# Routing rows to experts by one-hot products on TensorE in place of indirect gathers

## What was changed

Rows no longer go through HBM. The normalised tokens are kept as a high and a low part (`zhl`; ScalarE makes the first, GpSimd the second), VectorE builds for each expert eight one-hot matrices of 128 x 320 (`hot_e`), and TensorE multiplies (`dispatch`). The slot table is needed by the scatters alone: it is made behind expert 0's up products, transposed in one row block, and turned back. `down(e - 1)` stands behind the first chunk of `up(e)`, and `take_y` follows in ScalarE. Some buffers move to shared room so that the new ones fit.

```diff
--- TensorE
+            keep_clock(4, 0)
             pe.wait_ge(mask_ready, 1)
...
-            def turn_rows(e):
-                pe.wait_ge(gathered[e % XG], 16 * len(SC) * (e // XG + 1))
...
-                for c, (s, m) in enumerate(SC):
-                    ins = pe.transpose(bank[6][:, s:s + m], xg[0:m, e % XG, c, :], ident[0:m, 0:m])
+            def dispatch(e):
+                pe.wait_ge(xgT_ready, e) if e else pe.wait_ge(ls_ready, 1)
+                pe.wait_ge(zl_ready, NB)
+                for i in range(NT):
+                    if e == 1 and i == NT // 2:
+                        turn_slots()
+                    pe.wait_ge(oh_ready, NT * e + i + 1)
+                    for n in range(2):
+                        ins = pe.matmul(bank[6][:, 0:CAP], zhl[:, n, i, :], oh[:, i, :],
+                                        start=(i == 0 and n == 0), stop=(i == NT - 1 and n == 1))
                 ins.then_inc(xgT_psum, 1)
...
             def up(e):
                 pe.wait_ge(xh_ready, e + 1)
                 pe.wait_ge(wl_pool, e + 1) if e < 2 else pe.wait_ge(wl_ready, NF * (e - 1))
...
-                    if c == 2 and e < NE - 1:
-
-                        turn_rows(e + 1)
-                        if e:
-                            down(e - 1, [0])
+                    if c == 1 and e > 1:
+                        down(e - 1)
+                    if c == 2 and 0 < e < NE - 1:
+                        dispatch(e + 1)
...
-            keep_clock(6, 2)
-            turn_rows(0)
-            for e in range(NE - 1):
-                up(e)
-                if e:
-                    down(e - 1, [1, 2])
-
-            down(NE - 2, range(NC))
-            up(NE - 1)
+            dispatch(0)
+            up(0)
+            slots()
+            dispatch(1)
+            down(0)
+            for e in range(1, NE):
+                up(e)
             down_last()
--- ScalarE
-                if 2 <= e < NE - 1:
-                    take_y(e - 2)
...
+                    if e >= 2 and c == 0:
+                        take_y(e - 1)
...
-                    if e < NE - 1 and c == 1:
+                    if e < NE - 1 and c == (1 if e else NF - 1):
                         take_xgT(e + 1)
--- VectorE
+            def hot_e(e, lo, hi):
+
+                if e:
+                    dve.wait_ge(xgT_psum, e)
+                for i in range(lo, hi):
+                    dve.tensor_scalar(oh[:, i, :], slot_no, place_e[:, i, e:e + 1], None, ALU.is_equal)\
+                        .then_inc(oh_ready, 1)
...
+            hot_e(0, 0, NT)
...
+                    if 1 <= e < ND - 1 and c < 2:
+                        hot_e(e + 1, 4 * c, 4 * c + 4)
                     dve.wait_ge(silu_e, n + 1)
...
-                    if e < NE - 1 and c == 1:
+                    if e < NE - 1 and c == (2 if 0 < e < ND - 1 else 1 if e else NF - 1):
                         split_xgT(e + 1)
--- GpSimd
-            pool.wait_ge(rows_out, 16 * NB)
-            for e in range(XG + 1):
-                gather(e)
             pool.wait_ge(out_init, 16 * NB)
             for e in range(NE):
                 scatter(e)
-                if e + XG + 1 < NE:
-                    gather(e + XG + 1)
```

More of the change, by code:

```diff
@@ L44 @@
 NC = len(SC)
-POOL_HOT = 2
 POOL_N = NB - 2
 WR = 3
-XG = 4
+ND = NE
 EPS = 1e-5
@@ L77, in build @@
     scale_rows = x.rearrange("b (j s) d -> (b j) s d", j=NJ)[:, 0, :]
-    z_rows = nc.dram_tensor("z_rows", (TOK, P), F32, kind="Internal").ap()
-    z_tok = z_rows.rearrange("(i p) d -> p i d", p=P)
     with ExitStack() as stack:
@@ L140, in build @@
         he = room[:, 0:2 * NF * CAP].rearrange("p (n c s) -> p n c s", n=2, c=NF)
-        xg = room[:, 2560:2560 + XG * 384].rearrange("p (n c d) -> p n c d", n=XG, c=3)
         ye = x1[:, 0:6, :].rearrange("p (n c) d -> p n c d", n=2)
@@ L171, in build @@
         tqc = sb("tqc", [P, NT, P])
-        qT = sb("qT", [P, TOK], F16)
+        quant_room = room[:, :].bitcast(F16)
+        hq = quant_room[:, 0:3 * TOK].rearrange("p (c t) -> p c t", c=3)
+        hu = quant_room[:, 3 * TOK:4 * TOK].rearrange("p (n t) -> p n t", n=2)
+        qT = quant_room[:, 4 * TOK:5 * TOK]
         ffn_room = probsT[:, :, :, :, :].rearrange("p n j t m -> p (n j t m)")
@@ L177, in build @@
         th = ffn_room.rearrange("p (n t) -> p n t", n=4)
-        hu = sb("hu", [P, 2, HALF], F16)
-        hq = sb("hq", [P, 3, TOK], F16)
         dtmp = sb("dtmp", [P, 2, TPB, P])
@@ L218, in build @@
         idx_s = sb("idx_s", [P, NC, NE], U32)
-        idx_g = sb("idx_g", [P, NC, NE], U32)
         ws = sb("ws", [P, NC, NE])
@@ L225, in build @@
         whl32, xhl32 = whl[:, :, :, :].bitcast(F32), xhl[:, :, :, :].bitcast(F32)
-        xgT = sb("xgT", [P, CAP])
-        silu = sb("silu", [P, 2, CAP])
+        silu = ffn_room[:, 0:2 * CAP].rearrange("p (n s) -> p n s", n=2)
+        xgT = ffn_room[:, 2 * CAP:3 * CAP]
+        slotT = probs[0:3 * NE, 0, 0:CAP]
+        zhl = sb("zhl", [P, 2, NT, P], F32R)
+        zhl32 = zhl[:, :, :, :].bitcast(F32)
+        oh = sb("oh", [P, NT, CAP], F32R)
+        place_e = rt("place_e", NT, NE)
         rows_in, x_in, small_in, c32_in_s, c16_in_s, keys_in, wf_in, keysT_in, wqv_in = (
@@ L232, in build @@
                              "keysT_in", "wqv_in"))
-        w12_in = [sem(f"w12_in{e}") for e in range(NE)]
+        w12_in = [sem(f"w12_in{e}") for e in range(WR)]
         w3_in = [sem(f"w3_in{e}") for e in range(NE)]
@@ L268, in build @@
                              "rank_psum"))
[L269 to L272, removed]
+        out_init = sem("out_init")
+        pos_ready, tokens_ready, onehot_ready, slots_psum, slots_ready = (
+            sem(n) for n in ("pos_ready", "tokens_ready", "onehot_ready", "slots_psum", "slots_ready"))
         xgT_psum, xgT_ready, gu_e, silu_e, h_e, y_psum, y_ready = (
@@ L275, in build @@
         added = sem("added")
+        zh_ready, zl_ready, oh_ready, slotT_ready, slots_turned = (
+            sem(n) for n in ("zh_ready", "zl_ready", "oh_ready", "slotT_ready", "slots_turned"))
         wh_pool, wl_pool, wh_ready, wl_ready, xh_ready, xl_ready = (
@@ L286, in build @@
         HQ_ORDER = (1, 0, 2, 3, 4, 5)
-        SLOT_BANK = (7, 5, 4)
+        SLOTS, SLOT_COLS = bank[7], bank[5]
         SPREAD_BANK = {"x": 2, "h": 1}
-        Y_BANK = {NE - 3: (5, 7, 0), NE - 1: (5, 6, 7)}
+        Y_BANK = {0: (4, 7, 7), NE - 1: (5, 6, 7)}
         def y_out(e, c):
             m = SC[c][1]
-            if e in Y_BANK:
-                return bank[Y_BANK[e][c]][0:m, 0:P]
-            return bank[4 + e % 2][0:m, c * P:(c + 1) * P]
+            n = Y_BANK[e][c] if e in Y_BANK else 4 + e % 2
+            return bank[n][0:m, c * P:(c + 1) * P]
         S_C, S_M, S_H, S_DEN, S_LOG, S_ROW = 0, NT, 2 * NT, 3 * NT, 8 * NT, P
@@ L331, in load_w12 @@
                     sp.wait_ge(wl_pool, n + 1) if n < 2 else sp.wait_ge(wl_ready, NF * (n - 1))
-                sp.dma_start(w12[:, e % WR, :], w12_T[:, e, :]).then_inc(w12_in[e], 16)
+                sp.dma_start(w12[:, e % WR, :], w12_T[:, e, :]).then_inc(w12_in[e % WR], 16)
             for e in range(NE):
@@ L344, in _ @@
                 sp.dma_start(out_tok[:, tiles, :], x3[:, tiles, :]).then_inc(out_init, 16)
-                sp.wait_ge(z_pool["n"], (b + 1) * TPB) if b < POOL_N else sp.wait_ge(z_ready["n"], (b - POOL_N + 1) * TPB)
-                sp.dma_start(z_tok[:, tiles, :], z["n"][:, tiles, :]).then_inc(rows_out, 16)
             for e in range(WR + 2, NE):
@@ L350, in _ @@
             sp.wait_ge(out_init, 16 * NB)
-            sp.wait_ge(rows_out, 16 * NB)
         @block.gpsimd
@@ L401, in _ @@
             for e in range(2):
-                pool.wait_ge(w12_in[e], 16)
+                pool.wait_ge(w12_in[e % WR], 16 * (e // WR + 1))
                 pool.tensor_scalar(whl[:, e, 0, :], w12[:, e, :], 1.0, 0.0, ALU.mult, ALU.add).then_inc(wh_pool, 1)
@@ L431, in _ @@
                     pool_normalise("n", b - 1, x3)
+            for b in range(NB):
+                tiles = slice(b * TPB, (b + 1) * TPB)
+                pool.wait_ge(zh_ready, b + 1)
+                pool.tensor_tensor(zhl[:, 1, tiles, :], z["n"][:, tiles, :], zhl32[:, 0, tiles, :], ALU.subtract)\
+                    .then_inc(zl_ready, 1)
             pool.wait_ge(c16_in_s, 16)
@@ L438, in _ @@
                                chosen[:, :, :, :].rearrange("p k i e -> p k (i e)"), ALU.mult).then_inc(tokens_ready, 1)
[L440 to L454, removed]
             def scatter(e):
@@ L613, in _ @@
                 if t == 1 and 2 <= b < NB + 2:
+                    tiles = slice((b - 2) * TPB, (b - 1) * TPB)
+                    if b - 2 >= POOL_N:
+                        act.wait_ge(z_ready["n"], (b - 2 - POOL_N + 1) * TPB)
+                        act.activation(zhl[:, 0, tiles, :], z["n"][:, tiles, :], ACT.Copy).then_inc(zh_ready, 1)
                     act.wait_ge(zT_psum["n"], b - 1)
@@ L619, in _ @@
```

(114 more changed lines are left out.)

## The program it belongs to

```python
x = x + tanh(g_xattn[0]) * xattn(layernorm(x), ctx, ctx, scale)
x = x + tanh(g_ffn[0]) * quantised_ffn(layernorm(x))
x = x + tanh(g_xattn[1]) * second_xattn(layernorm(x), ctx)
x = x + tanh(g_ffn[1]) * moe(layernorm(x))

def moe(x):                              # 1024 tokens of 128, 8 experts, top 2, capacity 320
    xn = (xf - mu) / sqrt(var + 1e-05) * ln_gamma + ln_beta
    probs = softmax(clip(xn @ Wr.T))
    top_p, top_i = top_k(probs, 2)
    ...                                  # rank of each token within its expert, kept if rank < cap
    buf = zeros((E, cap, D)).at[e_s, pos].set(xn[t_s], mode='drop')
    gu = einsum('ecd,efd->ecf', buf, W12)
    h = silu(gu[..., :512]) * gu[..., 512:]
    y = einsum('ecf,edf->ecd', h, W3)
    y_slot = y[e_s, minimum(pos, cap - 1)] * (w_s * kept)
    return zeros((T, D)).at[t_s].add(y_slot)
```

## The kernel as it stood

| what | value |
|---|---|
| median of three runs | 213.31 us |
| profiled execution, its own time | 214.85 us |
| its span | 213.0 us |
| busy: TensorE / VectorE / ScalarE / GpSimd | 71% / 54% / 41% / 46% |
| GpSimd scatters (L464), 24 | 37.1 us busy |
| GpSimd gathers (L452), 24 | 23.6 us busy |
| chain of waits, shares of the span | TensorE 44%, VectorE 24%, issue 10%, DMA 7%, GpSimd 7%, ScalarE 5% |
| two products of L987 on the chain at full clock | 0.29 us |
| an expert's down products on the chain | 1.09 us (8 instructions) + 1.91 us (16) |
| turning of an expert's rows (L962) on the chain | 0.42 us |
| first up product of experts 2 and 3 | 143.36 and 150.49 us |
| granted TensorE clock, 110 to 120 us and 135 to 180 us | 0.52 and 1.00 |

### Profiler output for the unedited kernel

How to read it: one execution, slowest core, us unless ns; L and a number is a source line. 1 busy time by engine, 2 the same in 40 slices (tenths; PEclk the granted TensorE clock), 3 DMA queues, 4 the chain that set the end, 5 groups by cost and what they waited for, 6 DMA issues and landing times.

```text
span 213.0 us, 2869 instructions
## 1 busy us (share of the span) xinstructions
PE 150.4 (71%) x902; PEld 120.7 (57%) x902; DVE 114.9 (54%) x410; ACT 88.3 (41%) x220; POOL 97.5 (46%) x112
## 2 busy tenths in 40 slices
PE   0789797465148778999943957999999979856000
PEld 0356575341036457788832736799899969755000
DVE  4484776659789984666859501455446544021000
ACT  4352565548221464365232002667666856032000
POOL 1350843256133111033004177746788875765580
PEclk9999999959758999999985587999999999979655
DMA  4999800004200000001120011115443221212210
GB/s 133 301 328 313 340 5 2 0 0 118 79 0 3 3 0 0 0 28 49 51 74 3 0 31 43 45 38 115 130 96 73 17 39 12 25 14 18 24 12 0
DMA packets 13567, 13.65 MB, mean 64 GB/s; under 512 B 2149, under 2 KB 10993, under 8 KB 13425
## 3 DMA queue, kind: packets, MB, share of 16 engines
q1 hardware_dynamic: 9840, 11.21, 17.0%
q0 software_dynamic: 3712, 2.27, 7.6%
HBM read 11.47 MB, written 2.36 MB: 65 GB/s over the span
## 4 chain that ended last, share of the span: by engine, by line
PE 44%; DVE 24%; issue 10%; DMA 7%; POOL 7%; ACT 5%; SPq 0%; DVEq 0%; POOLq 0%; ACTq 0%
PE bank L993 7%; PE bank L681 6%; POOL out L464 6%; PE bank L710 5%; DMA out<-x,idx_s 5%; PE bank L982 4%; PE bank L987 4%; PE bank L734 3%; PE bank L983 3%; PE bank L912 3%; PE bank L950 2%; DVE h L1200 2%; PE bank L962 2%; DMA room<-z_rows,idx_g 1%; ACT x L647 1%
## 5 line engine op out<-in xcount | busy, mean ns | idle before, releaser
L464 POOL DMA_INDIRECT out<-x,idx_s x24 | 37.1, 1546 | 17.1 <-ACT x L647 10.1
L1460 DVE TENSOR_TENSOR room<-bank,silu 128x320 f32<-128x320 f32 x32 | 15.6, 491 | 30.6 <-ACT silu L660 29.8
L452 POOL DMA_INDIRECT room<-z_rows,idx_g x24 | 23.6, 983 | 11.9 <-issue 6.4
L993 PE MATMUL bank<-w,room 128*128 128x128 f32 (+1 forms) x192 | 25.4, 280 | 0.0
L982 PE MATMUL bank<-xhl,whl 128*128 128x320 f32 x64 | 22.0, 352 | 4.4 <-DVE room L1460 3.7
L993 PEld LDWEIGHTS bank<-w,room 128*128 128x128 f32 (+1 forms) x192 | 22.5, 174 | 1.5 <-issue 0.2
L983 PE MATMUL bank<-xhl,whl 128*128 128x320 f32 x64 | 20.2, 323 | 0.0
L660 ACT ACTIVATE silu<-bank 128x320 f32<-128x320 f32 x32 | 13.9, 437 | 14.0 <-PE bank L987 11.8
L982 PEld LDWEIGHTS bank<-xhl,whl 128*128 128x128 f32 x64 | 13.0, 202 | 6.2 <-DVE room L1460 3.7
L987 PE MATMUL bank<-xhl,whl 128*128 128x320 f32 x64 | 15.8, 330 | 0.2 <-DVE xhl L1450 0.2
L647 ACT ACTIVATE x<-bank,ws 128x128 f32<-128x128 f32 (+1 forms) x24 | 7.2, 362 | 14.5 <-DMA out<-x,idx_s 8.5
(11 more groups left out here) (231 smaller groups left out, 331.2 us busy)
## 6 DMA issues: line engine op xcount, KB each, us to landing
w<-w_T SPq DMA_DIRECT2D x8, 512.0 KB, 3.6
w<-w_T SPq DMA_DIRECT2D x8, 256.0 KB, 10.3
keysT<-ctx_T SPq DMA_DIRECT2D x1, 1024.0 KB, 6.6
keys<-ctx_keys SPq DMA_DIRECT2D x1, 768.0 KB, 6.2
out<-x_wt SPq DMA_DIRECT2D x4, 128.0 KB, 1.8
z_rows<-z_a SPq DMA_DIRECT2D x4, 128.0 KB, 1.8
x<-x SPq DMA_DIRECT2D x1, 384.0 KB, 4.0
room<-z_rows,idx_g POOLq DMA_INDIRECT x24, 2.6
```

The lines of the kernel that those rows point to most:

```text
L452: pool.indirect_dma_start(xg[0:m, e % XG, c, :], None, z_rows, bass.IndirectOffsetOnAxis(ap=idx_g[0:m, c, e:e + 1], axis=0))\
L464: pool.indirect_dma_start(out_rows, bass.IndirectOffsetOnAxis(ap=idx_s[0:m, c, e:e + 1], axis=0), ye[0:m, e % 2, c, :], None, bounds_check ...
L993: ins = pe.matmul(y_out(e, k), he[:, e % 2, c, s:s + m], w3[:, e, c, :], start=(c == 0), stop=(c == NF - 1))
L1460: dve.tensor_tensor(he[:, e % 2, c, :], bank[2 * (n % 2) + 1][:, 0:CAP], silu[:, n % 2, :], ALU.mult)\
```

## Forecast, written ahead of the run

Bounds: expert 0's start and how fast the last experts' results reach GpSimd's scatters. Expert 0 at 119, expert 7 at 195, expert 6's results near 199.5, plus 7.0, 10.6 and 0.3: 217 us, range 211 to 222.

## Timing with the edit

The edit cost 4.5% of the run time.

The changed kernel takes 223.56 us (222.44 to 224.71) against 213.19 us: 1.045 times as long, 95% interval 1.040 to 1.050. The profiled execution has a span of 222.9 us; its own time is 224.71 us.

A forecast was written before the change was run, and what follows sets the result against it.

The forecast's parts named there:

- The hole between experts: TensorE before each next expert: nothing covers the last silu, multiply and weight split any more, a hole of about 2.1 us.
- The dispatch: Each expert's sixteen dispatch products on TensorE: 16 x 0.15 = 2.4 us, against 0.4 for the turning.
- The clock: TensorE's products in the sum: 3.5 us up, 3.0 down, 2.4 dispatch per expert, with no clock fall allowed for.
- The start of expert 0: Expert 0's first product after the routing: near 119 us in place of 129.66, about 10.5 us earlier.
- The last scatter set: GpSimd's scatters at the kernel's end: one set lasts 7.0 us, the last runs 10.6 us to the end.
- The other side: VectorE and ScalarE close most of the hole, the period falls to 9.5 us, giving 210 us; faster by over 1%: 0.22.

## Looking back

### Why the prediction was right in direction and wrong in size

It said slower, 217 us, 211 to 222; measured were 223.56 us, against 213.19 before. The cause of the slowdown was named: TensorE stands idle in front of an expert, for 1.82 us, until the last piece of that expert's weights has been split. One consequence of it was not named: the lower clock that follows.

- **The hole between experts: right.** The forecast said that the down products, moved inside the next expert, leave TensorE without work while ScalarE and VectorE finish the last silu, multiply and weight split behind a backlog, about 2.1 us per expert. The trace shows 1.82 us, six times, each ended by VectorE's last weight split. With the down products put back between the experts the kernel took 214.6 us; with the next expert's weights split two chunks each behind chunks 0 and 1, and TensorE's order untouched, 211.0 us, 12.5 us less than the changed kernel. This wait, with the clock falls that follow it, is the main cause of the slowdown; with the wait cut to 0.40 us the changed kernel is 1.2% faster than the one before (ratio 0.988, 0.981 to 0.996).
- **The dispatch: right.** Sixteen products were put at 2.4 us per expert; they take 2.36 us on the chain at the higher clock. An expert was put at 11 us in all; it takes 10.92 us wherever the clock is full. That the sum fits so closely is partly luck: the up products take 3.9 us and not 3.5, the down products 2.8 and not 3.0, the hole 1.8 and not 2.1.
- **The clock: the step that failed.** The sum priced every product at the higher of the two clocks (2.4 GHz), and in the experts before the granted clock was indeed 1.00. But there TensorE was busy without a break (30.0 of the 30 us from 140 to 170). After the change it stands still in front of six experts, and in the down products behind three of these holes the granted clock is 0.61 to 0.63, mostly the lower level of 1.2 GHz: 4.4 us in place of 2.8. Idle products in the holes, which do nothing for the result, kept the clock at 1.00 and took the kernel from 223.6 to 219.0 us. That is 4.6 us of the 6.6 us by which the forecast was too low. The trace of the kernel before held a warning: behind a wait of 3.40 us in front of expert 7 the granted clock was 0.50 (from 188.82 to 192.20 us). The Trainium skill, page "TensorE: Matmul & The Clock Gate", section "HAM oscillation — how this bites in real kernels", describes such a pattern in a kernel whose waits, for DMA, were longer than these holes: after each wait the engine starts cold again. This trace agrees in three of six holes, each of 1.82 us, and not in the other three.
- **The start of expert 0: too early by 2.3 us.** Forecast near 119 us, it is 121.35. The eight compares took less than allowed (2.46 us for 2.9), but the first dispatch, priced at the higher clock too, ran at a granted clock of 0.62 (116 to 120.5 us) and took 4.07 us in place of 2.4, and the routing itself came later (its last step starts at 115.80, not 114.69 us). Part of this is spread between executions: in four more profiled executions with the same work up to there, expert 0 starts at 119.31 to 121.07 us.
- **The last scatter set: too long by 1.9 us.** From its start to the end were 10.6 us before and are 222.9 - 214.21 = 8.7 after. All five profiled kernels with the new routing show 8.6 to 8.7 us there. Nothing in the traces shows what the 1.9 us were; the forecast copied them. They cancel the 2.0 us by which expert 2 started later than forecast (142.56, not 140.6 us), and that is luck. What the clock leaves of the 6.6 us are small terms: expert 6's scatters start 0.7 us later after expert 7's first product than forecast, the clock's 1.6 us not counted, and the rest is rounding and the step from the profiled span to the median.
- **The other side** in the forecast, VectorE and ScalarE closing most of the hole at 9.5 us per expert and 210 us, did not happen in this order of work; with the next expert's weights split earlier it is what was measured (9.50 us, 211.0 us).

### What to carry to other kernels

Before moving a block of products, ask which wait of the same engine it was covering: these down products take about the same time in either place at the higher clock (2.8 us after, 1.09 + 1.91 = 3.0 us before), but in the old place two thirds of them hid the end of a chain on two other engines. Move the producers of that wait as well; here it was enough to do the same weight splits behind earlier chunks. And when TensorE, busy without a break before, gets a hole, price its clock too.

### What the runs showed of the hardware that was not expected

Short holes, one in each expert, were enough for TensorE's granted clock to fall. Behind three of six holes of 1.82 us it was 0.61 to 0.63 over about 4.5 us. With the down products put back between the experts one such hole was left, and behind it the clock fell once (0.66 from 144.0 to 148.2 us). With 1.46 us of each hole filled, or with the hole cut to 0.40 us, it stayed at 1.00 from 140 to 190 us. Why it fell after three holes of the changed kernel and not after the other three stays open.

A small VectorE instruction took four times as long beside a GpSimd one. In the timeline of the changed kernel:

```profile
105.58 0.16 DVE L1356 SCALAR_TENSOR_TENSOR rstd_n<-nt_n,y_n 128x2 f32<-128x2 f32 x1
...
108.65 0.72 POOL L436 TENSOR_TENSOR zhl<-z_a,zhl 128x256 fp32r<-128x256 f32 x1 [3.32 <-ACT zhl L601]
108.70 0.69 DVE L1356 SCALAR_TENSOR_TENSOR rstd_n<-nt_n,y_n 128x2 f32<-128x2 f32 x1
```

The instruction on VectorE has two columns and takes 0.16 us in the kernel before, and also in this one at 105.58 us, where no GpSimd instruction runs. Beside GpSimd's new subtraction it ends when that ends, at 109.39 us, on the chain to the routing. All five kernels with this subtraction show 0.69 us there. The Trainium skill, page "SBUF — State Buffer", section "SBUF: two separate sides", says that the two engines share a pair of ports under an exclusive lock, which a VectorE operation with two inputs in SBUF needs too while GpSimd reads there; the rows agree. A run without the subtraction was not tried, so the cause is not shown by an experiment.
